# Moving early expert outputs, and writing rows of maxima by DMA instead of by ScalarE copies

### Which function is being tuned?

```python
# x, ctx: (8, 512, 256)
q = split_heads(layernorm(x) @ Wq.T); k = split_heads(ctx @ Wk.T); v = split_heads(ctx @ Wv.T)
attn = softmax(where(mask, q @ k^T / sqrt(16), -inf))
x = x + merge_heads(attn @ v) @ Wo.T
xt = layernorm(x).reshape(4096, 256)
gates = softmax(xt @ Wg)                    # idx1, idx2: the two best of 8 experts, w1, w2: their shares
xe[idx, pos] += xt * keep                   # pos: place within the expert, keep: pos < capacity
ye = gelu(xe @ W1 + b1) @ W2 + b2
x = x + ye[idx1, pos1] * w1 * keep1 + ye[idx2, pos2] * w2 * keep2
```

### What was edited?

In the attention, `put_max` issues a DMA on ScalarE's queue instead of a ScalarE copy; the four puts of a group stand in the third and fourth quarter of one step (two each), where the copies stood in four places of that step and the next. `mput` counts 64 instead of 4 for a group. On GpSimd, the adds of early steps 0 and 1 are issued before and after the last batch's routing and scatter, ahead of the wait for `tiles_done`; that of step 2 takes the place of step 0, that of step 3 follows the table gathers of step 7, and the token gather of step 7 stands ahead of the add of step 4 instead of behind it. The token gather of step 5 is issued before the second table gather of step 6.

```diff
@@ -79,7 +79,7 @@
 GATE_SLOTS = [(10, 1), (11, 1), (11, 3), (12, 1), (14, 1), (14, 3), (15, 1), (15, 3)]
 
 PUT_STEPS = [14, 2, 6, 10]
-PUT_SLOTS = [(0, 2), (0, 3), (1, 1), (1, 2)]
+PUT_SLOTS = [2, 2, 3, 3]
 FIRST, MID, LAST, TAIL = range(4)
 
 
@@ -525,7 +525,7 @@
                 g, kt = j // QT, j % QT
                 if kt == 0 and hh == 0:
 
-                    pe.wait_ge(mput, 4 * (NG * b + g + 1))
+                    pe.wait_ge(mput, 64 * (NG * b + g + 1))
                 wait(pe, exp_rd, G * (STEPS * b + j) + hh - 1)
                 rows = slice(64 * (hh % 2), 64 * (hh % 2) + ROWS)
                 nc.tensor.matmul(psT[:, hh % 2, :],
@@ -793,7 +793,7 @@
                     nc.scalar.copy(h2T[:, i, :], psM[:, :]).then_inc(job_rd, 1)
                 elif what == "R":
                     nb = b + 1 if name[-1] == "n" else b
-                    wait(act, mput, 4 * (NG * nb + i - 1))
+                    wait(act, mput, 64 * (NG * nb + i - 1))
                     nc.scalar.copy(mx[:, i % 2, :], psM[:, :]).then_inc(job_rd, 1)
                 elif what == "M":
                     nc.scalar.copy(oN[:, i, :], psM[:, :]).then_inc(job_rd, 1)
@@ -810,8 +810,7 @@
                 par, pl = k // 2, k % 2
                 act.wait_ge(job_rd, ready)
                 r, m = 64 * par + MAXR, 32 * (2 * par + pl)
-                nc.scalar.copy(Qs[r:r + 2, q, 2 * g + pl, :].bitcast(F32R),
-                               mx[m:m + 2, g % 2, :]).then_inc(mput, 1)
+                act.dma_start(Qs[r:r + 2, q, 2 * g + pl, :], mx[m:m + 2, g % 2, :]).then_inc(mput, 16)
 
             act.wait_ge(wload, 16 * 6)
             for dst, src in ((wq_sb, Qlo), (wk_sb, Klo)):
@@ -841,11 +840,11 @@
                         if hh == 1:
                             for name in amid:
                                 job(b, kind, name, q)
-                        for s in range(2):
-                            if (s, hh) in PUT_SLOTS and j - s in PUT_STEPS and (j - s != 14 or kind != LAST):
-                                g = PUT_STEPS.index(j - s)
-                                ready = number(b, kind, "R0n" if g == 0 else f"R{g}") + 1
-                                put_max(b + (1 if g == 0 else 0), g, PUT_SLOTS.index((s, hh)), 1 - q if g == 0 else q, ready)
+                        if hh in PUT_SLOTS and j in PUT_STEPS and (j != 14 or kind != LAST):
+                            g = PUT_STEPS.index(j)
+                            ready = number(b, kind, "R0n" if g == 0 else f"R{g}") + 1
+                            for k in (k for k in range(4) if PUT_SLOTS[k] == hh):
+                                put_max(b + (1 if g == 0 else 0), g, k, 1 - q if g == 0 else q, ready)
                         if (j, hh) == (10, 3) and kind != FIRST:
                             gate(b)
                     for name in after:
@@ -1562,15 +1561,32 @@
                 for s in range(RING):
                     early_tokens(s)
 
+            def add_outputs(s, u, c, tokens):
+
+                pool.wait_ge(y_done, 2 * s + c + 1)
+                pool.sem_inc(pool_step, 1)
+                g.indirect_dma_start(out_rows, bass.IndirectOffsetOnAxis(ap=tokens.bitcast(U32), axis=0),
+                                     y[:, u, c, :], None, compute_op=ALU.add, bounds_check=NTOK - 1,
+                                     oob_is_err=False).then_inc(added, 16)
+
+            def early_add(s):
+
+                wait(pool, added, 32 * s)
+                for c in range(2):
+                    add_outputs(s, s % RING, c, early_meta[:, s, c, 2:3])
+
+            out_rows = out.rearrange("b t d -> (b t) d")
+
             batches(pool, body)
             inverse_root(mv2, r2, ln2_stat, ln2_rs, NB)
             keep(NB)
             pool.wait_ge(x_tr, 1)
             pool.sem_inc(pool_step, 1)
             early_tokens(4)
+            early_add(0)
             routes(NB, TAIL)
             scatter(NB)
-
+            early_add(1)
 
             def gather_meta(s, u, c):
 
@@ -1591,40 +1607,25 @@
                     g.indirect_dma_start(X[:, u, c, :], None, h2d[:, :], bass.IndirectOffsetOnAxis(
                         ap=meta_in[:, v, c, 2:3].bitcast(U32), axis=0)).then_inc(g_x[u], 16)
 
-            def add_outputs(s, u, c, tokens):
-
-                pool.wait_ge(y_done, 2 * s + c + 1)
-                pool.sem_inc(pool_step, 1)
-                g.indirect_dma_start(out_rows, bass.IndirectOffsetOnAxis(ap=tokens.bitcast(U32), axis=0),
-                                     y[:, u, c, :], None, compute_op=ALU.add, bounds_check=NTOK - 1,
-                                     oob_is_err=False).then_inc(added, 16)
-
-            def early_add(s):
-
-                wait(pool, added, 32 * s)
-                for c in range(2):
-                    add_outputs(s, s % RING, c, early_meta[:, s, c, 2:3])
-
-            out_rows = out.rearrange("b t d -> (b t) d")
-
             pool.wait_ge(tiles_done, 1)
             pool.wait_ge(scat, 16 * 2 * QT * NB)
             pool.wait_ge(x1_st, 32 * NB)
             for c in range(2):
                 gather_meta(5, 1, c)
-            for c in range(2):
-                gather_meta(6, 2, c)
+            gather_meta(6, 2, 0)
             gather_tokens(5, 1, 1)
-            early_add(0)
+            gather_meta(6, 2, 1)
+            early_add(2)
             gather_tokens(6, 2, 1)
             for c in range(2):
                 gather_meta(7, 3, c)
-            for s in range(1, EARLY):
-                early_add(s)
+            early_add(3)
+            gather_tokens(7, 3, 1)
+            early_add(4)
 
             def expert_step(s, u, r):
 
-                if not isinstance(s, int) or s + 2 < SUPER:
+                if not isinstance(s, int) or EARLY < s < SUPER - 2:
                     gather_tokens(s + 2, (u + 2) % RING, r + (u + 2) // RING)
                 pool.wait_ge(added, 32 * s)
                 if not isinstance(s, int) or s + 3 < SUPER:
```

### What does the profiler show before the change?

The page is one execution under the profiler, slowest core; times in us unless marked ns, Lnnn a source line. Parts: engine busy times, 40 slices in busy tenths (PEclk is TensorE's granted clock), DMA queues, the critical chain, the costliest instruction groups (busy, mean ns, idle before and its releaser), DMA issues.

```text
span 1207.9 us, 23275 instructions
## 1 busy us (share of the span) xinstructions
PE 1064.5 (88%) x7072; PEld 735.8 (61%) x7073; DVE 762.9 (63%) x1465; ACT 767.5 (64%) x1481; POOL 574.2 (48%) x709
## 2 busy tenths in 40 slices
PE   3288899999998999999888888849999999999996
PEld 1133344344443434434333488849999999999996
DVE  2176677777776777777755267525666665666663
ACT  2047867768776776777757555526767667676763
POOL 5104132342623526235245444656776777676652
PEclk9769999998998989989878599979999999999998
DMA  7829195491953918629116844666545432132310
GB/s 207 105 51 151 65 127 174 73 176 54 132 169 67 183 56 121 180 48 182 54 51 239 321 149 106 175 162 170 131 118 131 119 69 38 38 48 39 50 26 1
DMA packets 66009, 137.60 MB, mean 114 GB/s; under 512 B 13220, under 2 KB 31596, under 8 KB 64356
## 3 DMA queue, kind: packets, MB, share of 16 engines
q1 hardware_dynamic: 36900, 81.27, 32.8%
q0 software_dynamic: 28880, 54.23, 17.7%
q10 hardware_dynamic: 144, 1.05, 0.2%
HBM read 75.70 MB, written 37.28 MB: 94 GB/s over the span
## 4 chain that ended last, share of the span: by engine, by line
PE 63%; DVE 10%; issue 7%; ACT 7%; DMA 6%; POOL 4%; DVEq 1%; POOLq 0%; SPq 0%; ACTq 0%
PE psT L711 15%; PE psMax L694 15%; PE psO L542 8%; PE psT L531 7%; PE psM L563 5%; DVE negmax L964 4%; ACT probs L773 3%; PE psMax L517 2%; PE psM L593 2%; PE psM L577 2%; DMA Qs<-zrows 2%; DMA out<-y,early_meta 2%; ACT Qs L813 2%; PE psM L569 1%; PE psO L680 1%
## 5 line engine op out<-in xcount | busy, mean ns | idle before, releaser
L964 DVE TENSOR_REDUCE negmax<-psMax 128x2 f32<-128x1024 f32 x256 | 310.1, 1222 | 114.3 <-PE psMax L517 112.9
L773 ACT ACTIVATE probs<-psT 128x512 f32<-128x512 f32 x512 | 286.7, 600 | 80.5 <-PE psT L531 75.9
L531 PE MATMUL psT<-Qs,Ks 51*128 51x512 f32 x512 | 217.0, 495 | 37.1 <-ACT probs L773 24.1
L694 PE MATMUL psMax<-XT,W1cur 128*128 128x256 f32 x1872 | 234.6, 284 | 2.2 <-DVE W1cur L1294 2.2
L711 PE MATMUL psT<-Ws,hT 128*128 (+1 forms) x1872 | 233.3, 284 | 1.1 <-DVE hT L1302 1.1
L517 PE MATMUL psMax<-Ks,Qs 51*128 51x512 f32 x512 | 211.6, 499 | 23.2 <-DMA Qs<-zrows 18.4
L694 PEld LDWEIGHTS psMax<-XT,W1cur 128*128 128x128 f32 x1872 | 229.8, 190 | 2.6 <-DVE XT L1282 2.5
L890 ACT ACTIVATE hg<-psMax,bcur 128x256 f32<-128x256 f32 x312 | 130.8, 471 | 156.3 <-PE psMax L694 149.5
L711 PEld LDWEIGHTS psT<-Ws,hT 128*128 128x128 f32 x1872 | 226.2, 191 | 1.5 <-DVE hT L1302 1.0
L1302 DVE TENSOR_TENSOR hT<-hg,hT 128x512 fp32r<-128x512 f32 x156 | 104.6, 690 | 137.0 <-ACT hT L883 137.0
L531 PEld LDWEIGHTS psT<-Qs,Ks 51*128 51x128 f32 x512 | 87.4, 200 | 168.8 <-ACT probs L773 115.4
(11 more groups left out here) (199 smaller groups left out, 1102.0 us busy)
## 6 DMA issues: line engine op xcount, KB each, us to landing
wparts<-wsplit POOLq DMA_DIRECT2D x16, 1024.0 KB, 5.5
Ws<-wparts SPq DMA_DIRECT2D x32, 512.0 KB, 4.0
Ws<-wparts SPq DMA_DIRECT2D x10, 1024.0 KB, 11.4
raw<-W POOLq DMA_DIRECT2D x16, 512.0 KB, 7.2
Qs<-Qhi SPq DMA_DIRECT2D x32, 256.0 KB
Ks<-Khi SPq DMA_DIRECT2D x32, 256.0 KB
Wraw<-W SPq DMA_DIRECT2D x16, 512.0 KB, 3.3
Wraw<-W SPq DMA_DIRECT2D x5, 1024.0 KB, 5.6
```

The source lines that it names most:

```text
L531: nc.tensor.matmul(psT[:, hh % 2, :], Ks[rows, q, 2 * g + hh // 2, kt * P:(kt + 1) * P].bitcast(F32R), Qs[rows, q, 2 * g + hh // 2, :].bit ...
L694: last = nc.tensor.matmul(psMax[:, f // 2, half], W1cur[:, w, k, f * P:(f + 1) * P].bitcast(F32R), XT[:, a, k, :].bitcast(F32R), start=(k ...
L773: nc.scalar.activation(probs[:, j % 2, hh, :], psT[:, hh % 2, :], ACT.Exp, scale=SCALE).then_inc(exp_rd, 1)
L964: v.tensor_reduce(both[:, :, QT * (pair % 2) + qt], psMax[:, 2 * (qt % 2):2 * (qt % 2) + 2, :], AX, ALU.max, negate=True).then_inc(max_rd, 1)
```

### How fast was the old version?

| what | value |
|---|---|
| time, median of 3 runs | 1206.79 us (1206.42 to 1214.86) |
| profiled execution: its own time, its span | 1209.45 us, 1207.9 us |
| TensorE matmul busy | 1064.5 us (88%) |
| ScalarE busy | 767.5 us (64%) |
| VectorE busy | 762.9 us (63%) |
| GpSimd busy | 574.2 us (48%) |
| chain of waits, by engine | PE 63%, DVE 10%, issue 7%, ACT 7%, DMA 6%, POOL 4% |
| chain of waits, two of its lines | DMA out<-y,early_meta 2%; ACT Qs L813 2% |
| one transfer of 32 KB (zrows<-oq), issue to landing | 2.2 us |

### Did it help?

Change in run time: +4.9%.

| kernel | median | lowest to highest | ratio to before, 95% interval |
|---|---|---|---|
| before | 1206.99 us | 1206.42 to 1214.86 | |
| after | 1267.53 us | 1263.99 to 1272.23 | 1.0486, 1.0439 to 1.0533 |

The change makes the kernel 4.9% slower. The profiled execution took 1272.23 us, with a span of 1270.5 us.

A forecast was written before the change was run, and what follows sets the result against it. TensorE was taken as nearest its limit in the attention and held up by GpSimd's order of work at the change-over. Sum: 1207 - 16 - 1 (step 5's gather) + 1 (steps 8 to 10) - 9 = 1182 us, range 1164 to 1201.

The forecast's parts named there:

- The change-over: Change-over to the experts: step 7's token gather goes out near 780 instead of 803.60, behind two fewer adds; -16 us.
- The attention: Attention: ScalarE loses four copies per group, about 24 us on the chain of waits; less than half taken, -9 us.
- the landing: Attention: a put lands in some 2 us, within the step the new slots leave, unless staging of queries and keys interferes.
- The rival: Attention puts late behind staging, 1 us at each of 32 groups; half the change-over's gain lost; about 1230 us; slower 0.07.
- ScalarE's relief: Attention: each copy holds ScalarE 616 ns, 128 times; a transfer's issue takes 460 ns, partly hidden under the running exponential.

### Why was the prediction wrong?

I forecast 1182 us; the kernel took 1267.53. **The cause is that TensorE waits for the rows of maxima: a put of 4 KB by DMA lands up to 10.5 us after its issue when it runs beside bulk transfers, and the product that needs it could start sooner.** Of the 73 us that the DMA puts cost (1267.53 us against 1194.44 us with the new order of the adds and the old copies), 65 were gone when two of the four groups of each batch, those beside the staging of queries and keys, went back to copies (1202.60 us). Cutting the staging's bytes to an eighth from the third batch on brought the cost of the DMA puts from 73 to 25 us (1216.30 against 1191.53 us with copies), and cutting GpSimd's weight transfers too brought the time to 1201.51 us.

- **The change-over** (forecast: 16 us less, as the gather of expert step 7 goes out ahead of two adds): right in mechanism and nearly in size. With the new order of the adds alone and the old copies the kernel took 1194.44 us against 1208.84, a ratio of 0.9899 (0.9823 to 0.9975); TensorE's wait for gathered rows fell from 20.8 to 7.1 us. In the whole change the experts' stage was only 6 us shorter than before (521.5 against 527.9 us; 512.7 with the new order alone), as its tables came 8 us later after the end of the attention, for a reason that was not settled; so some 9 of the 73 us lie there.
- **The attention** (forecast: 9 us less): here the prediction failed; it took 69 us more (689 against 620). The step was the landing: "some 2 us", within the slack of the slots unless the staging of queries and keys interferes. I took 2.2 us from one transfer of 32 KB on GpSimd's queue and set it against puts on ScalarE's queue, half of which lie beside the staging. That transfer met full DMA engines too (share 0.98 from 20.49 to 22.69 us), so it was neither a quiet case nor a measure of what a put would meet. With idle DMA engines a put did land in 1.70 us; with a DMA share of 1.08 in the window it took 9.55 us, and TensorE stood 4.27 us. In the kernel after, TensorE's product waited 50.4 us for the puts in 15 places; its weight load waited 28.7 us in 6, in part the same stalls (one ended at 99.7 us for both, after 4.92 and 5.75 us).
- **The rival** named this mechanism (late puts behind the staging, 1 us at each of 32 groups, 1230 us), but sized it too small, and "slower" as a whole had a chance of 0.07: fewer groups are late, each by several microseconds (50.4 us in 15 places, 3.4 us on average).
- **The clock** was not in the sum at all. With the same 3044 matmuls TensorE was busy 20 us more in the attention, at a mean granted clock of 0.86 instead of 0.89. After one wait of 4.27 us a stretch ran at 0.57 on average, and the product took 0.79 us instead of 0.50.
- **ScalarE's relief** (616 ns for each copy, against an issue of 460 ns partly hidden under the exponential) was small: 460 ns was read on SyncE's queue, and an issue holds ScalarE's queue for 0.57 us. After two of them the next exponential began 1.48 us after the one before it (342.70 to 344.18), and in the kernel before, with one copy between, 1.27 us (347.17 to 348.44). With DMAs that TensorE does not wait for added to the copies the kernel took 1202.89 us, 8 more than without, in overlapping intervals. How much of the 8 to 10 us by which the kernels with fewer late puts stayed above those with copies is this hold was not settled; those intervals overlap too.

The Trainium skill, "DMA: Bandwidth & Descriptors", section "Issuing engines are not separate DMA queues", states that DMAs started by different engines run on the same 16 DMA engines and interleave. The runs agree: a transfer on ScalarE's queue took 9.55 us beside SyncE's staging and some 5.5 us beside GpSimd's stores, which are on other queues, and 1.70 us without them. The same page of the Trainium skill, section "Queues, rings and completion order", states that a DMA engine goes round its queues and changes only at the end of a packet. A landing that grows from 1.70 to 9.55 us beside the transfers of other queues fits that, but no run here shows the turn-taking itself, and what the 9.55 us are made of stays open.

### What carries over to other kernels?

A small DMA has no fixed latency: here the same 4 KB took from 1.70 to 10.5 us. Before one replaces a copy, look at what else is on its way in the very window in which it will be issued, and set the landing under that load against the slack of its consumer. A full window is a warning and not a measure: 32 KB on another queue landed in 2.2 us at a share of 0.98, and one put took 6.59 us at a mean share of 0.15. A landing is safely read only from a transfer of the same shape, on the same queue, beside the same traffic. Moving 0.6 us of work off an engine that is not the limit bought nothing here, while a late semaphore stopped the engine that is, and TensorE then paid again at a lower granted clock (0.57 in the 6.5 us after a wait of 4.27 us). When two edits come together, time each alone: here a gain of 14 us was hidden under a loss of 73.

### What did the runs show of the hardware?

A 4 KB transfer inside SBUF took 1.70 us to land with idle DMA engines (share 0.01), some 5.5 us beside weight stores (0.66 to 0.84) and 9.55 us beside the staging (1.08), up to 10.5 us in other batches. The mean share did not settle it: one such transfer took 6.59 us at 0.15, and 32 KB on GpSimd's queue took 2.2 us at 0.98. A DMA issue on ScalarE's queue held that queue for 0.57 us, and two of them put off the next exponential (1.48 us from start to start) more than one 616 ns copy did (1.27 us).
